# Delta-rule attention: VectorE work moved between levels and state, gate products later, eight tiles a turn, and an earlier norm in the window attention

## The chip, the cores and the metric

One core of a Trainium2 chip. The time is the device time of one execution in microseconds; the median of several runs counts.

## The reference

Input `x` of (32, 256, 128), four blocks one after the other, each added to its input after a layer norm: a gated delta-rule attention, a top-1 mixture of experts, a window attention (16 heads, window 64), and a full attention with a top-2 mixture of experts. The change lies in the first and in the third. What the first computes, for 16 heads of 64:

```
qkvz = x @ W_in                     # q, k, v, z
qkv  = silu(conv4(q, k, v))         # causal depthwise taps, 4 of them
beta = sigmoid(b);  g = -exp(A_log) * softplus(a + dt_bias)
q = l2norm(q) / 8;  k = l2norm(k)
def step(S, (q, k, v, g, b)):       # over the tokens of a sequence
    S = S * exp(g)
    S = S + outer(k, (v - k @ S) * b)
    return S, q @ S
y = scan(step, 0, ...)
y = norm_w * y * rsqrt(mean(y*y) + 1e-6) * silu(z)
return y @ W_o
```

The third: `softmax(q k^T / sqrt(8)) v` over the 64 keys that end at each token, then `@ Wo`.

## The kernel before, in words

**Tiles of the delta loop.** A tile holds 64 tokens of each of two sequences (128 rows, 16 heads). A sequence pair takes four tiles (`STEPS`), 16 pairs make 64 tiles. The loop runs 16 turns of `U = STEPS` tiles; every engine has its own queue of instructions, written out by hand per tile, and the engines meet through semaphores. In a tile's queue stand the work of tile t and, ahead of it, parts of the tiles t+1 and t+2.

**Inside a tile.** The scan is done in blocks: a triangular system over the 64 tokens is inverted by doubling, in the levels 0 to 5. At each level TensorE computes `a.l.0` and `a.l.1` (two halves of eight heads, `join_a`), VectorE masks each into `yb` (or `T`, or `last`), TensorE computes `t.l.0`, `t.l.1` (`join_t`), and ScalarE writes the result into `T`; `join_tt` transposes it and ScalarE writes `TT`. Beside them, in the same levels, the previous tile's right-hand sides are solved: products `r1` to `r4` and `o` (`solve` on TensorE, `correct` on VectorE, each in two halves). `T` has to begin with the identity's odd columns (a copy at the end of `first_level`), and `TT` with the masked transposes of the two halves (the two instructions of `first_level`).

**Banks.** TensorE's results go to eight banks in three rings: `proj` (two banks: v1, z0, z1, k0, k1, v0 in each tile), `to_act` (four, emptied by ScalarE) and `to_dve` (two, emptied by VectorE). A ring is filled and emptied in the fixed order of its list of names (`act_slot`, `dve_slot`); a fill waits until the bank's use before has been emptied. In `to_dve` the order around a tile's end is `kq.0` to `kq.3`, `out`, `a.0.0`, `a.0.1`; in the levels `a.l.0, r.0, a.l.1, r.1`; after them `s.0, s.1, sq` (the last without `s` in the first tile of a sequence).

**Gates.** `taps` are the projections with the convolution's taps (four matmuls of 512 columns a chunk); `gate_tap` the z projections, z1 in two halves of 256 columns. ScalarE takes a tanh of each, VectorE's `silu` finishes it (`k2`, `v2`, `z2`). The z products read `hTz`, a copy that GpSimd makes of the tile's rows (line 1485) when z1 is complete; `h_to_sbuf` on ScalarE overwrites those rows for the tile t+2 and waits for that copy (`kept_ready`). The queries have their convolution on GpSimd (`convolve`), a tanh on ScalarE (`tanh_q`), `silu_q` on VectorE (line 1523), then `squares_q` on ScalarE and `query_squares` on TensorE (line 954: sixteen matmuls of sixteen columns). `scale_k` (line 1534) multiplies k by its norm; TensorE transposes it (line 971). GpSimd's `gate_o` (line 1433) multiplies o by the gate z, after z1's silu.

**State.** From the second tile of a sequence on, TensorE forms the state's increment (`state`, line 1120), VectorE adds it (line 1664), and TensorE multiplies k and q with the state (`from_state`, line 1134). The first tile of a sequence skips all three, and GpSimd clears the state after the last (`state_past`).

**End of a tile** (`decayed`): the k transposes, the k1 taps, the products of k and q (line 1002), the turn of the gated output (`turn_y`, with `scale_z` on VectorE before it), `project_out` (line 983), the first two v0 taps of the next tile's work; VectorE ends with `first_level` and `add_out` (line 1552), which empties `out`.

**Window attention.** 32 sequences, two tiles each (`t` = 0, 1), four tiles in a body of the loop. VectorE: `normalize_out`, `tops`, `maxima`, `add_out`, then for t = 0 `values` and `norm_h` (line 3250, the norm of the sequence two ahead), for t = 1 `keys`. TensorE begins t = 1 with `turn_h` (line 2981), which needs that norm, and `turn_back` (line 3087), which needs the one bank of the ring `to_dve_win`.

Of the kernel before, what the change touches and what calls it, by code (L numbers as in the profile page):

```python
# [21 lines left out]
TPB = 2  # L22
NB = 2
# [702 lines left out]
def delta_attention(nc, c, w, x_all, mr, gates, decay_rows, turns, sendings):  # L726
# [10 lines left out]
    U = STEPS  # L737
    N = turns * U
    HALF = P // 2

# [6 lines left out]
    def dve_slot(t):  # L747
# [4 lines left out]
        state = t > 0  # L752
# [9 lines left out]
    with ExitStack() as ctx:  # L762
# [70 lines left out]
        kd_ready = signal("kd_ready", U - 1)  # L833
# [4 lines left out]
        rhs_ready = signal("rhs_ready", U - 1)  # L838
        S_ready = signal("S_ready", U - 1)
# [45 lines left out]
        def kd_of(b, t):  # L885

            return kd_ready.sem, kd_ready.at(b, t % U + 1 + t // U * (U - 1))
# [30 lines left out]
        def _(pe):  # L918
# [88 lines left out]
            def decayed(b, t):  # L1007
# [4 lines left out]
                done = 2 if t > 0 else 0  # L1012
# [140 lines left out]
            with pe.Fori(0, turns) as b:  # L1153
                for t in range(U):
# [6 lines left out]
                    for l in range(1, LEVELS):  # L1161
                        step = f"r{l}" if l < 5 else "o"
                        for G in range(2):
# [9 lines left out]
                            if l == 4:  # L1173
                                gate_tap(b, f"z{G}", 0 if G == 1 else None)
                        if l == LEVELS - 1:
                            actb.was_done(pe, b, t, "h")
                            taps(b, shifted[t % 2], "k0", 0, 4)
                            if t > 0:
                                state(b, t)
# [7 lines left out]
                        if l == 4:  # L1187
                            turn_h(b, t + 2, "h")
                            gate_tap(b, "z1", 1)
# [3 lines left out]
                    if t > 0:  # L1193
# [17 lines left out]
        def _(act):  # L1211
# [8 lines left out]
            def h_to_sbuf(b, f, name, kept=True):  # L1220
# [4 lines left out]
                lead = blank[:, :, :] if f % U == 0 else by_seq(shifted[1 - f % TPB][:, LEAD, :])[:, :, BS - LEAD:]  # L1225
# [84 lines left out]
            def right_side(b, t):  # L1310

                if t == 1:
                    proj.was_done(act, b, t - 1, "v1")
                else:
                    act.wait_ge(rhs_ready.sem, rhs_ready.at(b, max(t - 1, 0)))
# [58 lines left out]
        def _(pool):  # L1374
# [75 lines left out]
            def state_past(b, t):  # L1450

                lone_wait(pool, dveb.full.sem, dveb.full.at(b, dveb.uses.at(t, "qs.1")), pool_passed)
                if t == U - 1:
# [6 lines left out]
            def decayed(b, t):  # L1460
                gate_o(b, t)
                if t != U - 2:
                    f = bass.ds(b * U + t + 1, 1) if t >= 0 else slice(0, 1)
                    if t > 0:
# [9 lines left out]
                if t > 0:  # L1474
                    state_past(b, t)
# [16 lines left out]
        def _(dve):  # L1492
# [61 lines left out]
            def decayed(b, t):  # L1554
                actb.was_done(dve, b, t, "k.1")
                if t != U - 2:
# [19 lines left out]
                first_level(b, t + 1)  # L1576
                add_out(b, t)

            def first_level(b, f):

                dve.wait_ge(mb_ready.sem, mb_ready.at(b, NHB * (f + 1)))
                for s in range(NB):
                    dve.tensor_tensor(TT[f % 2][of(s), :, of(s)], mTb[of(s), :, of(s)],  # L1583
                                      c["mask0"][of(s), :].unsqueeze(1).to_broadcast([BS, H0, BS]), ALU.mult
                                      ).then_inc(tt_ready.sem, 1)
                dve.tensor_copy(T[:, :, 1:P:2], c["identb"][:, 1:P:2].unsqueeze(1).to_broadcast([P, H0, HALF]))

            def correct(b, t, step, half):
# [7 lines left out]
                elif t != 1:  # L1596
# [26 lines left out]
            sum_squares_o(0, -1)  # L1623
            decayed(0, -1)
            with dve.Fori(0, turns) as b:
                for t in range(U):
# [6 lines left out]
                    for l in range(1, LEVELS):  # L1633
                        step = f"r{l}" if l < 5 else "o"
                        for G in range(2):
# [7 lines left out]
                            else:  # L1643
# [4 lines left out]
                                        [P, 8, NB, n]), ALU.mult).then_inc(dveb.done.sem, 1)  # L1648
                            correct(b, t, step, G)
# [4 lines left out]
                        if l == 4:  # L1654
# [1902 lines left out]
```

## Time and profile before

| what | value |
|---|---|
| three runs | 6077.84 us median, 6057.86 to 6098.86 |
| the profiled execution | 6087.45 us, span of its instructions 6085.7 us |
| busy in the span | PE 5156.0 us (85%), DVE 3611.1, ACT 2854.3, POOL 2789.0 |
| delta loop | about 445 to 3450 us |
| window attention | about 3950 to 4690 us |

PE is TensorE, DVE VectorE, ACT ScalarE, POOL GpSimd, SP SyncE; times in microseconds unless marked ns. In a row of the timeline stand the start, the duration, the engine, the line of the kernel, the operation, result and operands, and how many instructions are merged; in brackets the idle time of the engine before it and what ended it.

### The profile page before, as it was taken

What the parts mean: (1) busy time and instruction counts of PE and PEld (TensorE: products, weight loads), DVE (VectorE), ACT (ScalarE), POOL (GpSimd) and SP (SyncE); (2) the same over time, 40 slices, a digit from 0 to 9 for tenths busy, and PEclk for the clock granted to TensorE, in tenths of its full rate; (3) what the DMA queues carried; (4) which work ended last, traced back from release to release, by engine and by line L of the source; (5) the groups of instructions that cost most, each with busy time, mean ns of one, the idle gap of its engine ahead of it and who ended that gap; (6) DMA issues with size and microseconds to landing.
All of it is one profiled execution on the core that took longest, in us unless ns stands there. A gap on an engine that the chain in (4) does not pass through costs nothing. (4 is left out here: it accounts for less than half of the span.)

```text
span 6085.7 us, 206341 instructions
## 1 busy us (share of the span) xinstructions
PE 5156.0 (85%) x78381; PEld 3866.5 (64%) x78382; DVE 3611.1 (59%) x6984; ACT 2854.3 (47%) x5746; POOL 2789.0 (46%) x3045
## 2 busy tenths in 40 slices
PE   4899999999999999999999776688887899994496
PEld 3666666666666666666666555566665666663496
DVE  6666666666666666666666664544444666664443
ACT  1555555555555555555555413333332455451175
POOL 5766666666666666666666533400001000005453
PEclk9999999999999999999999988899898999995598
DMA  3000000000000000000000103200000000001124
GB/s 111 20 25 25 24 25 25 23 24 23 25 25 24 25 24 25 24 25 25 24 25 25 39 20 65 66 1 0 0 0 2 1 0 0 0 0 54 36 70 128
DMA packets 126297, 167.29 MB, mean 27 GB/s; under 512 B 33016, under 2 KB 110880, under 8 KB 123052
## 3 DMA queue, kind: packets, MB, share of 16 engines
q1 hardware_dynamic: 94924, 123.07, 6.7%
q0 software_dynamic: 14080, 26.64, 1.3%
q10 hardware_dynamic: 16640, 8.39, 0.7%
q8 instruction: 469, 7.68, 0.5%
q14 instruction: 184, 1.51, 0.1%
HBM read 118.84 MB, written 105.69 MB: 37 GB/s over the span
## 5 line engine op out<-in xcount | busy, mean ns | idle before, releaser
L934 PE MATMUL bank<-wc,shifted 128*128 128x512 f32 (+1 forms) x2344 | 1055.9, 570 | 19.0 <-issue 15.7
L1324 ACT ACTIVATE TT<-bank 128x512 bf16<-128x512 f32 x640 | 374.0, 595 | 540.7 <-PE bank L1060 289.4
L934 PEld LDWEIGHTS bank<-wc,shifted 128*128 128x128 f32 x2344 | 403.6, 194 | 299.3 <-issue 287.0
L1411 POOL TENSOR_TENSOR qa<-qa,qt 128x512 f32<-128x512 f32 x390 | 487.7, 1272 | 34.8 <-POOL qt L1406 34.8
L1406 POOL TENSOR_TENSOR qt<-qp,cq 128x256 f32<-128x256 f32 x780 | 474.6, 639 | 23.2 <-POOL qa L1411 23.2
L1089 PE MATMUL bank<-X,kqe 64*64 64x64 f32 x12480 | 447.1, 221 | 24.7 <-DVE rb L1593 19.6
L1640 DVE TENSOR_TENSOR yb<-bank,masks 128x512 bf16<-128x512 f32 x512 | 352.0, 687 | 185.6 <-PE bank L1041 185.6
L1089 PEld LDWEIGHTS bank<-X,kqe 64*64 64x64 f32 x12480 | 399.7, 134 | 71.1 <-issue 52.5
L1324 ACT ACTIVATE T<-bank 128x512 bf16<-128x512 f32 x512 | 287.1, 595 | 252.4 <-PE bank L1053 250.4
L3280 DVE TENSOR_REDUCE mxp_full<-bank_full 128x2 f32<-128x512 f32 x524 | 325.7, 685 | 108.7 <-PE bank_full L3029 108.7
L1041 PEld LDWEIGHTS bank<-T,mTb 128*128 128x128 bf16 x5120 | 202.7, 97 | 253.1 <-ACT T L1324 81.1
L1791 POOL IOTA ids_l1m<- 128x128 int32 x1 | 0.2, 244 | 754.0 <-POOLq L3497 754.0
L2791 POOL MEMSET ob<- 128x128 f32 x1 | 0.2, 204 | 738.5 <-POOLq L2904 738.5
L1041 PE MATMUL bank<-T,mTb 128*128 128x64 bf16 x5120 | 258.8, 193 | 85.0 <-ACT T L1324 48.0
L1433 POOL TENSOR_TENSOR z<-z,o_rows 128x1024 f32<-128x1024 f32 x66 | 155.0, 2349 | 349.7 <-DVE z L1512 349.7
L1447 POOL TENSOR_SCALAR_AFFINE_SELECT kqe<-kqe 128x512 f32<-128x512 f32 x260 | 171.5, 660 | 312.8 <-DVE kqe L1568 283.6
L3198 ACT ACTIVATE pr_full<-bank_full 128x512 f32<-128x512 f32 x516 | 266.4, 603 | 93.5 <-PE bank_full L3058 93.5
L1240 ACT ACTIVATE th<-bank 128x512 f32<-128x512 f32 x391 | 232.2, 594 | 47.3 <-PE bank L934 34.8
L3277 DVE TENSOR_REDUCE mxp_win<-bank_win 128x4 f32<-128x508 f32 x264 | 163.0, 681 | 145.1 <-PE bank_win L3020 145.1
L1593 DVE TENSOR_TENSOR rb<-v,bank 128x512 bf16<-128x512 f32 x260 | 178.1, 685 | 116.1 <-PE bank L1089 116.1
L1583 DVE TENSOR_TENSOR TT<-mTb,mask 64x1024 bf16<-64x1024 bf16 x130 | 125.6, 966 | 204.3 <-ACT mTb L1289 202.3
L1217 ACT ACTIVATE X<-bank 128x512 f32<-128x512 f32 x262 | 142.3, 595 | 194.7 <-PE bank L1079 169.2
(547 smaller groups left out, 12974.1 us busy)
## 6 DMA issues: line engine op xcount, KB each, us to landing
sent_l0f<-blank_l0f SPq DMA_DIRECT2D x64, 528.0 KB
sent_l1m<-blank_l1m SPq DMA_DIRECT2D x64, 528.0 KB
xin<-sent_l1m SPq DMA_DIRECT2D x139, 66.0 KB
taken_l1m<-back_l1m SPq DMA_DIRECT2D x16, 512.0 KB, 8.7
xin<-sent_l0f SPq DMA_DIRECT2D x75, 66.0 KB
x_sb<-in_L_attn_x_dram SPq DMA_DIRECT2D x32, 128.0 KB, 2.9
cw_stage<-in_L_attn_conv_w_dram SPq DMA_DIRECT2D x4, 1024.0 KB, 6.5
x_rows<-x_sb ACTq DMA_DIRECT2D x8, 512.0 KB, 11.8
```

Of the source, the lines that this page charges most:

```text
L934: mm = pe.matmul(bk[:, cols], src[:, j, :], w["wc"][:, j, at * 512 + cols.start:at * 512 + cols.stop], start=(j == 0), stop=(j == TAPS - 1 ...
L1041: mm = pe.matmul(bk[:, i * HALF:(i + 1) * HALF], mTb[:, hh, :], left(T[:, hh, :], l), start=True, stop=True)
L1089: mm = pe.matmul(bk[of(s), i * D0:(i + 1) * D0], a[of(s), hh, :], X[of(s), hh, :], start=True, stop=True)
L1240: nc.scalar.activation(th[:, n % 2, :], proj.banks[n % 2][:, :], ACT.Tanh, scale=1.0 if ch[0] == "v" else 0.5).then_inc(th_ready.sem, 1)
L1324: nc.scalar.activation(dst, bk[:, :].rearrange("p (h a u) -> p h a u", h=8, u=1 << l), ACT.Copy).then_inc(actb.done.sem, 1)
L1406: ins = pool.tensor_tensor((qt if n else qa)[:, H, of(s)], qp[:, H, at:at + BS], tap, ALU.mult)
L1411: ins = pool.tensor_tensor(qa[:, H, :], qa[:, H, :], qt[:, H, :], ALU.add)
L1447: pool.affine_select(out=v, in_=v, compare_op=ALU.not_equal, fill=1.0, base=-s * BS, pattern=[[0, HALF_H], [-1, BS]], channel_multiplier=1 ...
L1593: ins = dve.tensor_tensor(rb[:, hs, :], v2[:, hs, :], bk, ALU.subtract)
L1640: dve.tensor_tensor(group(yb, G), bk[:, :].rearrange("p (a n) -> p a n", n=HALF), c["masks"][:, l, :].unsqueeze(1).to_broadcast([P, 8, HAL ...
L3198: nc.scalar.activation(pr[0:KEYS, u % 2, i, :], bk[0:KEYS, :], ACT.Exp, scale=SCALE).then_inc(st.done.sem, 1)
L3280: dve.tensor_reduce(mxp[:, 2 * first:2 * first + 2, at], bk[:, :].rearrange("p (s k) -> p s k", s=2), AX, ALU.max).then_inc(sc.done.sem, 1)
```

## The change

In the delta loop: (1) a turn has eight tiles, two sequence pairs, with all conditions on the tile's place in its sequence rewritten (`goes_on`, `carried`); the loop has 8 turns. (2) The first half of `first_level` stands before `add_out` and the second after it; the copy of T's odd columns becomes a step of its own, `odd_columns`. (3) `silu_q` moves from behind level 4 to behind level 5; `scale_k` and `odd_columns` follow it, ahead of the state's addition. (4) v0's and v1's silu move from behind level 3 into level 4, each between the mask and the correction of its half. (5) The gate product z0 moves from level 4's first half to its second, z1's first half to where its second half was, and the second half into level 5. In the window attention, for t = 0, `norm_h` stands before `add_out`, and before `values`.

```diff
-    U = STEPS
+    U = 2 * STEPS
     N = turns * U
+    def goes_on(t):
+        return t > 0 and t % STEPS > 0
+    def carried(t):
+        return t // STEPS * (STEPS - 1) + t % STEPS
...
@@ TensorE, levels
                             if step:
                                 solve(b, t, step, G)
-                            if l == 4:
-                                gate_tap(b, f"z{G}", 0 if G == 1 else None)
+                            if (l, G) == (4, 1):
+                                gate_tap(b, "z0")
+                            if (l, G) == (LEVELS - 1, 0):
+                                gate_tap(b, "z1", 1)
                         if l == LEVELS - 1:
                             actb.was_done(pe, b, t, "h")
                             taps(b, shifted[t % 2], "k0", 0, 4)
-                            if t > 0:
+                            if goes_on(t):
                                 state(b, t)
...
                         if l == 4:
                             turn_h(b, t + 2, "h")
-                            gate_tap(b, "z1", 1)
+                            gate_tap(b, "z1", 0)
...
@@ VectorE, end of a tile
                 product(3)
-                first_level(b, t + 1)
+                first_level(b, t + 1, 0)
                 add_out(b, t)
+                first_level(b, t + 1, 1)

-            def first_level(b, f):
+            def first_level(b, f, s):
                 dve.wait_ge(mb_ready.sem, mb_ready.at(b, NHB * (f + 1)))
-                for s in range(NB):
-                    dve.tensor_tensor(TT[f % 2][of(s), :, of(s)], ...)
+                dve.tensor_tensor(TT[f % 2][of(s), :, of(s)], ...)
+
+            def odd_columns():
                 dve.tensor_copy(T[:, :, 1:P:2], c["identb"][:, 1:P:2]...)
...
@@ VectorE, levels
+                            if l == 4:
+                                if G == 0:
+                                    dveb.was_done(dve, b, t, "r3.1")
+                                silu(b, f"v{G}", v2)
                             correct(b, t, step, G)
...
-                        if l == 4:
-                            silu_q(b, t + 1)
-                        if l == 3:
-                            dveb.was_done(dve, b, t, "r3.1")
-                            silu(b, "v0", v2)
-                            silu(b, "v1", v2)
-                    if t > 0:
-                        dve.wait_ge(S_ready.sem, S_ready.at(b, t - 1))
+                    silu_q(b, t + 1)
+                    scale_k(b, t)
+                    odd_columns()
+                    if goes_on(t):
+                        dve.wait_ge(S_ready.sem, S_ready.at(b, carried(t - 1)))
                         for s in range(NB):
                             ...
                     squares_by_token(b, t + 1)
-                    scale_k(b, t)
                     sum_squares_o(b, t)
...
@@ window attention, VectorE
+            def norm_next(b, u):
+                if u == 0:
+                    dve.wait_ge(scales_ready.sem, scales_ready.at(b, 1))
+                norm_h(b, u // TPB + 2, am_use(u - 1, "hT") if u else 4)
...
                     maxima(b, 0)
+                    if window and t == 0:
+                        norm_next(b, u)
                     add_out(b, u, u)
                     if t == 0:
                         values(b, 1 - p)
-                        if u == 0:
-                            dve.wait_ge(scales_ready.sem, scales_ready.at(b, 1))
-                        norm_h(b, turn + 2, am_use(u - 1, "hT") if u else 4)
+                        if not window:
+                            norm_next(b, u)
...
-        delta_attention(..., tiles // STEPS, sendings)
+        delta_attention(..., tiles // (2 * STEPS), sendings)
```

## Rows read from the trace of the kernel before

**Rows 1.** Busy time by engine over the delta loop, with granted clock (PEclk).
```profile
445.00:3450.00 3005.00, 2754.84 (x46947) 2013.64 (x46944) 1971.85 (x2896) 1659.49 (x2994) 1963.74 (x2076) 0.99 0.08 24
```

**Rows 2.** Waits of TensorE, 500 to 3400 us: total, times, longest.
```profile
PE bank L1029 <- DVE x_sb L1552: 51.6, 42, 1.3
```

**Rows 3.** Timeline of TensorE: front of a tile, then front of a turn.
```profile
2124.68 1.88 PE L934 MATMUL bank<-wc,shifted 128*128 128x512 f32 x4
...
2130.58 0.40 PE L1041 MATMUL bank<-T,mTb 128*128 128x64 bf16 x8
...
2229.35 1.95 PE L934 MATMUL bank<-wc,shifted 128*128 128x512 f32 x4 [1.36 <-issue]
...
2233.88 0.40 PE L1041 MATMUL bank<-T,mTb 128*128 128x64 bf16 x8
```

**Rows 4.** Timeline of all engines, levels 4 and 5 and state of one tile.
```profile
2147.99 0.54 POOL L1485 COPY x_sb<-shifted 128x128 f32<-128x128 f32 x1 [0.34 <-PE bank L961]
...
2148.90 0.22 ACT L1226 ACTIVATE hT<-blank_lead 128x6 f32<-128x6 f32 x1
...
2151.58 0.59 ACT L1240 ACTIVATE th<-bank 128x512 f32<-128x512 f32 x1
...
2152.88 0.68 DVE L1512 SCALAR_TENSOR_TENSOR z<-th,bank 128x512 f32<-128x512 f32 x1
2153.73 2.35 POOL L1433 TENSOR_TENSOR z<-z,o_rows 128x1024 f32<-128x1024 f32 x1 [5.20 <-DVE z L1512]
...
2157.01 1.29 DVE L1664 TENSOR_TENSOR S<-S,bank 128x512 f32<-128x512 f32 x2 [3.45 <-PE bank L1120]
...
2157.76 0.95 PE L954 MATMUL bank<-pick,sqT 128*128 128x16 f32 x7 [0.22 <-DVE S L1664]
```

**Rows 5.** The three moved VectorE steps: one line's ns (min/median/max), two of the timeline.
```profile
L1523 DVE SCALAR_TENSOR_TENSOR qa<-qt,qa x130: 683/691/1077, 156.9 to 3427.6; 128x512 f32<-128x512 f32 x130
...
2159.85 1.22 DVE L1534 TENSOR_TENSOR k<-k,rs 128x1024 f32<-128x1024 f32 x1
...
2126.80 1.04 DVE L1586 COPY T<-identb 128x1024 bf16<-128x1024 bf16 x1
```

**Rows 6.** VectorE beside GpSimd: timeline at two places, and one line's ns.
```profile
2123.30 1.90 POOL L1457 TENSOR_TENSOR S<-S,gate_past_all 128x1024 f32<-128x1024 f32 x1
...
2124.68 1.07 DVE L1583 TENSOR_TENSOR TT<-mTb,mask 64x1024 bf16<-64x1024 bf16 x1 [3.11 <-ACT mTb L1289]
...
L1583 DVE TENSOR_TENSOR TT<-mTb,mask x130: 682/999/1068, 179.9 to 3456.9; 64x1024 bf16<-64x1024 bf16 x130
...
47.77 5.95 POOL L298 TENSOR_TENSOR wc<-win_stage,cw_stage 128x512 f32<-128x512 f32 x4
...
48.02 5.79 DVE L526 TENSOR_SCALAR gate_h<-x_sb,mr 128x128 f32 x4
```

**Rows 7.** Timeline of TensorE, state's place in a sequence's first tile.
```profile
2054.50 1.94 PE L954 MATMUL bank<-pick,sqT 128*128 128x16 f32 x16
...
2058.00 1.09 PE L971 MATMUL bank<-ident,k 128*128 128x128 f32 x8 [1.12 <-DVE k L1534]
```

**Rows 8.** Busy time and clock: after query squares; two turns of the window attention.
```profile
2107.40:2110.80 3.40, 3.40 (x67) 2.58 (x67) 3.37 (x4) 2.16 (x4) 2.17 (x2) 0.51 0.05 10
...
4170.15:4190.97 20.82, 18.34 (x381) 13.25 (x381) 9.75 (x21) 7.35 (x15) 0.00 (x0) 1.00 0.00 0
...
4213.26:4238.41 25.15, 22.65 (x380) 16.02 (x381) 9.76 (x21) 7.35 (x15) 0.00 (x0) 0.80 0.00 0
```

**Rows 9.** Window attention: one wait, line 2981's first and last start, two timeline rows.
```profile
PE bank_win L2981 <- DVE h_win L3250: 46.1, 32, 1.6
...
L2981 PE MATMUL bank_win<-ident,h_win x64: 272/323/470, 3965.3 to 4665.5; 128*128 128x128 f32 x64
...
4212.07 0.55 DVE L3264 COPY va_win<-bank_win 127x384 f32<-127x384 f32 x1
...
4213.59 1.06 PE L3087 MATMUL bank_win<-ident,oT_win 128*128 128x128 f32 x4
```

## What was predicted

> **What bounds the kernel now.** I read the busy time by stretches first. The delta loop (from 445 to 3450 us) takes half the span; in it TensorE is busy for 2755 of 3005 us at a granted clock of 0.99, no other engine for more than 1972 us [rows 1]. So TensorE sets the pace, and this change takes no work from it: what can be won is its idle time. The waits of TensorE name that: the largest item is 51.6 us before line 1029 (the level-zero product of the second half), released by VectorE's `add_out`, 42 times of some 1.23 us [rows 2]; the turn's own back edge shows as a pause "issue" of 1.36 us [rows 3]. Then the timeline of single tiles shows the order of events around each moved instruction. All times of the tail below are in the clock of the tile from 2126 to 2178 us, one of the 48 tiles that carry state; the other 16 start a sequence and skip it.
>
> **Front of a tile: gain.** Level zero's second half fills a bank that `add_out` must free. Today VectorE does both halves of `first_level` and the copy of the odd columns before it. From the first v0 tap to the first product of level 1 TensorE takes 2130.58 - 2124.68 = 5.90 us; at the start of a turn, where the pause of 1.36 us let VectorE catch up, 2233.88 - 2229.35 = 4.53 us [rows 3]. After the change only one half (about 1 us) stands ahead of `add_out`, which then ends near 2126.0, before TensorE comes to line 1029 at 2126.6; the rest of `first_level` and the two level-zero masks end by 2128.4, before 2129.2, when level 1 would read T. So 1.37 us goes at six of eight fronts. The front inside the longer turn loses the back edge: at least its 1.36 us, with what it delays about 1.5. That front loses no stall of its own, since it had none. Per turn of eight 6 x 1.37 + 1.5 = 9.7, x 8 turns = **78 us gained**; bounds 60 (48 x 1.23) and 80.
>
> **Level 4 and 5: nothing gained.** v0 and v1 between the masks and the corrections put r4's first half 0.7 us later; its bank is the one that r4's second half fills, so TensorE, which has lost the z0 product as filler there, waits some 0.5 + 0.7 us. z0 after r4 and z1's second half after `o.0` fill holes at level 5 instead. Followed instruction by instruction, the k0 taps start about 0.2 us later than before, which is part of the delays below; bounds -0.9 (both holes filled for nothing) and +0.7.
>
> **The end of z1 moves a chain.** GpSimd copies `hTz` only when the z1 product is complete (copy at 2147.99, released by that product); ScalarE's `h_to_sbuf`, in its queue ahead of both tt.4 columns and the tanh of z1, waits for that copy (2148.90; tanh of z1 at 2151.58) [rows 4]. Today the wait is hidden behind the tanh of z0. With the second half of z1 after `o.0` the product comes 2.7 later and the copy ends at 2151.2. From ScalarE's first copy to the tanh it is 2.68 us today, with a wait for TensorE of some 0.6 in it, so 2.05 then: the tanh runs from 2153.3 to 2153.9. So z1's silu on VectorE starts at 2153.93 in place of 2152.88: **1.05 us later**.
>
> **What now stands between z1 and the state.** Before, VectorE was idle for 3.45 us between z1's silu and the state's addition, and TensorE's query squares (2157.76) wait for the first addition to free a bank, 0.75 us after it starts [rows 4]. Into that gap go `silu_q` (two instructions of 0.69 that overlap by 0.09: 1.29), `scale_k` (1.22) and the odd columns (1.04 in the rows) [rows 5]: 3.55 us into 3.45, and 1.05 of the gap are gone already. Without any more the addition starts at 2157.8, the squares at 2158.56: 0.8 us late.
>
> **VectorE and GpSimd hold each other.** z1's silu also releases GpSimd's gate product (2.35 us, both inputs in SBUF) [rows 4]. In the trace, a VectorE mask at 2124.68 beside a GpSimd product that ran until 2125.20 took 1.07 us, where the fastest of its line takes 0.68; early in the kernel four VectorE scalings of only 128x128 took 5.79 us beside four GpSimd products of 5.95 us, in step with them [rows 6]; and `silu_q` itself took 1.08 once [rows 5]. The two take turns by whole instructions. So I expect: first half of `silu_q` to 2155.2, the gate product to 2157.4, second half of `silu_q` to 2157.95, `scale_k` to 2159.2, odd columns (0.6 when not held: 1.04 less the 0.44 that GpSimd still ran) to 2159.8, the addition from 2159.7, the squares at 2160.45: **2.7 us late**. What `scale_k` no longer delays afterwards (the sums of o) returns 0.13, since ScalarE's squares of o start only when the query squares end. 48 x 2.57 = 123 us lost; without the hold 48 x 0.67 = 32.
> The Trainium skill (SBUF — State Buffer, section "Who interferes with whom") states that a VectorE instruction with two SBUF inputs and a GpSimd instruction that reads SBUF exclude each other for the whole instruction. By that rule the sum is the one with the full hold; by the 0.52 us alone that the rows show for such a pair of lines (2124.68 to 2125.20) it would be -78 + 25 + 57 x 0.52 + 8 - 56 = -71, 6007 (the terms are those of rival 1).
>
> **Tiles without state.** The squares there wait for ScalarE's square of `qa`, which follows `silu_q`: its second half ends at 2157.95 - 101.67 = 2056.3 in the clock of the tile shown, the square at 2057.4, against 2054.50 today: 2.9 late. In return k is ready in time, and the 1.12 us before the k transposes goes [rows 7]; the transposes start at 2059.75 for 2058.00, and behind them I find 1.7 us late at the z transposes too. 16 x 1.7 = 27 lost (without the hold 0.4 gained each, 7 in all).
>
> **Clock.** In one state tile of the turn the granted clock fell to 0.51 (the 1.2 GHz level) from 2107.4 to 2110.8, after TensorE had passed the last join, the short wait and the sixteen-column squares [rows 8]; the mean of 0.99 over the loop [rows 1] leaves room for about one such fall in each of the 16 turns. What TensorE does in 3.4 us at half speed costs at most 1.7; since some of it fills waits, I take 1.2. With a pause of 2.7 us at just that place I expect more falls. The nearest rows are the window attention's, where a turn takes 20.82 us at full clock and 25.15 when the clock is down behind its pause of 1.44 [rows 8]: its 31 turns from first to last take 700 us [rows 9], 55 more than 31 x 20.82, so at least 55 / 4.33 = 13 of them had such a fall. 13 of 31 is 26 of 64 tiles; between that and all 64, less 16, lie 10 to 48 more, 12 to 58 us; I take 29 of them, **35 lost**, with 0 as the lower bound.
>
> **Eight tiles a turn** beyond the back edge: the same instructions are fetched once each, SyncE's loads and blanks keep their places and run beside; nothing taken.
>
> **Window attention.** 32 waits of `turn_h` for `norm_h`, 46.1 us [rows 9]. With the norm right behind the maxima, while TensorE still multiplies the values, the pause goes; but `turn_back`, next in its queue, needs the bank that `values` frees at 4212.62, so it starts at 4212.68 instead of 4213.59: 0.91 x 32 = 29 gained. `add_out` comes behind the two norms and frees its bank, as I follow it, just ahead of the values. Of the 55 us by which the clock lengthens these turns, the shorter pause may keep all or none; I take half, 27. **56 gained**, bounds 29 and 84.
>
> **The sum.** -78 + 123 + 27 + 35 - 56 = +51 us. The profiled execution took 6087.45 us (span 6085.70), 9.6 above the median of the three runs, 6077.84. 6087.45 + 51 = 6138, and on the median's scale **6129**. About 1% (61 us) is what a measurement of this kernel can tell from no change.
>
> **Rivals.**
> (1) Not slower: VectorE isn't held by the gate product. Place: the second half of `silu_q`. The tail then costs 32 - 7, the front gives 78, the window 56, and the pause of 0.8 brings no more falls of the clock: -109, about 5969. For: no row shows these two lines side by side. Against: rows 6. Each us of hold costs 57 (125 over 2.2); with the clock's 35 growing alongside (16 a us), the change is slower than before from about 1.5 us of hold on.
> (2) The hold is there, the clock stays up in the delta loop and is restored in the window attention: -78 + 150 - 84 = -12, about 6066. For: most tiles of today can have no fall after the same squares, with a mean of 0.99.
> (3) The clock stays down longer after 2.9 us of idling, as in the window attention (4.3 a fall): 64 falls of some 2.5 us in place of 35 add 125: 6254.
> (4) The change doesn't do what it says at the front: something else holds line 1029, the T columns for instance; then 78 shrinks towards 11 (the back edges), 6196. Against: at the turn's start, with VectorE level, no wait is shown.
>
> **How the numbers follow.** Forecast 0.52 (6066 to 6181: the clock at 0 to 58, the window at 84 to 29), rival 1 0.19, rival 2 0.17, rivals 3 and 4 together 0.12. Slower by over 1% (over 6139): nearly half of the forecast, 0.24, and rivals 3 and 4, 0.36; faster by over 1% (below 6017): rival 1 and the lower edge of rival 2, 0.21; within: 0.43. The range leaves out the outer parts of rivals 1 and 3: 5980 to 6215.
>
> **What the profile after would show.** Right: no wait of line 1029 for VectorE, the gap of the front 4.5 us; z1's silu about 1 us later; one of the `silu_q` pair, or `scale_k`, stretched to 2 us or more beside the gate product; a wait of line 954 of 2 to 3 us released by the state's addition, or by ScalarE's square in tiles without state; seven back-edge pauses where fifteen were; more stretches at half clock there; `turn_h` in the window stage without a wait, line 3087 with one near 0.6. Wrong: `silu_q` at 1.3 us throughout (rival 1), or z1's silu not later, which gives back 1 us in each tile.

## The result, and the profile after

The changed kernel took 6148.75 us (median of 4 runs, 6148.12 to 6170.52), the kernel before 6088.35 beside it (four runs, 6057.86 to 6098.90): ratio 1.0116, 95% interval 1.0070 to 1.0162. That is 60 us slower; the forecast was 51 slower, 6129. The profiled execution has a span of 6144.5 us where the one before had 6085.7, 58.8 more.

**Where the time went.** The spans of the stages can be read from the first and last start of one line each (the output projection, the two stages' turn of h). The delta loop takes 3458.4 us, 150.3 more; the window attention, from its first `turn_h` to its last, 657.2, 81.9 less. The stages that nothing touches differ too: the first mixture of experts +6.0, the full attention +12.5, the last stage -31.6, the start +4.1. So +51 was nearly met by two larger numbers of opposite sign, and these are what has to be explained.

First the stretches that answer to [rows 1] (stretch, its length, busy us and count by engine, granted clock of TensorE, DMA share, GB/s) and the two window stages (before, then after):

```profile
445.00:3450.00 3005.00, 2733.91 (x44657) 2013.86 (x44656) 1976.81 (x2762) 1594.86 (x2863) 1841.12 (x1995) 0.95 0.07 23
4086.80:4744.00 657.20, 597.19 (x12181) 430.91 (x12181) 315.28 (x676) 231.72 (x480) 14.95 (x16) 0.99 0.00 0
2038.00:2044.00 6.00, 5.98 (x85) 4.41 (x86) 3.60 (x6) 2.52 (x4) 1.02 (x3) 0.73 0.03 8
```
```profile
3926.40:4665.50 739.10, 655.22 (x12181) 467.45 (x12182) 316.12 (x678) 235.96 (x481) 14.92 (x16) 0.90 0.00 0
```

In the delta loop the clock is 0.95 for 0.99, in the window attention 0.99 for 0.90. The third row is one tile right after its query squares: 0.73. Summed over slices of 4 us (length x 2 x (1 - granted clock)), the delta loop was at the 1.2 GHz level for 68 us before and for 354 after. In both, 14 of these come as the loop runs out. The other 54 came in 16 places before, each behind the query squares of a state tile; the other 340 after lie at the query squares of all 64 tiles.

TensorE's waits of the delta loop (500 to 3400 us) and of the window attention, which answer to [rows 2] and [rows 9]: what waited, for whom, us in total, times, longest.

```profile
PE bank L962 <- DVE S L1678: 100.9, 41, 2.5
PE bank L962 <- ACT sqT L1269: 31.7, 13, 2.5
...
PE bank L942 <- issue: 8.1, 7, 1.6
```
```profile
PE bank_win L3100 <- DVE va_win L3277: 23.1, 32, 0.7
PE bank_win L2994 <- DVE h_win L3263: 22.5, 1, 22.5
```

No wait of level zero for `add_out` is left (51.6 us before). The query squares (line 962, 954 before) wait 2.46 us in each state tile for the state's addition, and as long for ScalarE's square where a tile has no state. In the window attention the 32 waits of `turn_h` are gone; one at the stage's start is left, and `turn_back` (line 3100) waits 0.72 instead.

The tail of one state tile, which answers to [rows 4 to 6], and a front ahead of it, which answers to [rows 3] (timeline: start, duration, engine, line, operation, result and operands, count, and in brackets the idle time before and who ended it; TensorE, then VectorE, then GpSimd, then TensorE at a tile without state):

```profile
2004.11 1.88 PE L942 MATMUL bank<-wc,shifted 128*128 128x512 f32 x4
2005.83 0.64 PE L1037 MATMUL bank<-identb,mTb 128*128 128x64 bf16 x16
...
2008.57 0.40 PE L1049 MATMUL bank<-T,mTb 128*128 128x64 bf16 x8
...
2030.20 3.70 PE L942 MATMUL bank<-wc,shifted 128*128 128x512 f32 x8
2033.83 1.16 PE L1128 MATMUL bank<-X,kd 64*64 64x64 f32 x64
2034.92 0.64 PE L1079 MATMUL bank<-TT,last 128*128 128x64 bf16 x16
2038.02 1.96 PE L962 MATMUL bank<-pick,sqT 128*128 128x16 f32 x16 [2.46 <-DVE S L1678]
```
```profile
2031.56 0.69 DVE L1522 SCALAR_TENSOR_TENSOR z<-th,bank 128x512 f32<-128x512 f32 x1 [0.58 <-ACT th L1250]
2032.17 3.45 DVE L1533 SCALAR_TENSOR_TENSOR qa<-qt,qa 128x512 f32<-128x512 f32 x2
2035.54 1.21 DVE L1544 TENSOR_TENSOR k<-k,rs 128x1024 f32<-128x1024 f32 x1
2036.68 0.72 DVE L1598 COPY T<-identb 128x1024 bf16<-128x1024 bf16 x1
2037.30 1.27 DVE L1678 TENSOR_TENSOR S<-S,bank 128x512 f32<-128x512 f32 x2
```
```profile
2032.41 2.66 POOL L1443 TENSOR_TENSOR z<-z,o_rows 128x1024 f32<-128x1024 f32 x1 [3.48 <-DVE z L1522]
```
```profile
2145.45 1.79 PE L962 MATMUL bank<-pick,sqT 128*128 128x16 f32 x12 [2.40 <-ACT sqT L1269]
```

The `silu_q` pair takes 3.45 us for 1.29. Its first half is done by about 2032.86 and the second ends at 2035.62, 0.55 behind the end of GpSimd's gate product (2032.41 + 2.66 = 2035.07): the second half waits for what is left of that product. `scale_k`, the copy and the state's addition follow without a gap, and 0.72 after the addition's start the squares. The front runs from 2004.11 to 2008.57, 4.46 us (5.90 before).

**The delta loop by stretches of a tile.** Each of the 63 tiles between the second and the last query squares can be cut at the start of five lines. The means, in us (47 tiles with state, 16 that begin a sequence, by the tile whose squares open the cut):

| stretch | before, state | after, state | before, no state | after, no state |
|---|---|---|---|---|
| query squares to k transposes | 7.25 | 8.80 | 3.50 | 3.36 |
| k transposes to output projection | 9.88 | 9.84 | 12.30 | 12.72 |
| output projection to level 1 | 7.64 | 6.45 | 7.55 | 6.25 |
| level 1 to k0 taps | 21.59 | 21.64 | 21.60 | 21.64 |
| k0 taps to next squares | 5.08 | 7.43 | 5.59 | 7.82 |

The last line mixes two kinds of next squares: in state tiles 5.59 became 7.82, in tiles without state 4.00 became 6.55 to 6.64. Times their counts the lines give -77 for the front, +3 for the levels, +146 for the squares' delay and +75 behind them: 148 of the 150.

### The profile page after: what moved, and what is told of

It is laid out like the page before. It is cut to its first block and busy times, and to the rows that moved or that the text cites. A ratio compares the mean times of both kernels' runs of the same rounds, so it can differ in the third digit from the quotient of the medians.

```text
span 6144.5 us, 206165 instructions
## 1 busy us (share of the span) xinstructions
PE 5232.7 (85%) x78381; PEld 3945.9 (64%) x78382; DVE 3724.5 (61%) x6984; ACT 2861.1 (47%) x5746; POOL 2746.2 (45%) x3045
## 5 line engine op out<-in xcount | busy, mean ns | idle before, releaser
L942 PE MATMUL bank<-wc,shifted 128*128 128x512 f32 (+1 forms) x2344 | 1077.4, 580 | 11.4 <-issue 8.1
L942 PEld LDWEIGHTS bank<-wc,shifted 128*128 128x128 f32 x2344 | 416.0, 200 | 303.9 <-issue 289.6
L962 PE MATMUL bank<-pick,sqT 128*128 128x16 f32 x1040 | 182.8, 322 | 162.0 <-DVE S L1678 118.2
L962 PEld LDWEIGHTS bank<-pick,sqT 128*128 128x128 f32 x1040 | 176.1, 264 | 170.5 <-DVE S L1678 124.0
L1443 POOL TENSOR_TENSOR z<-z,o_rows 128x1024 f32<-128x1024 f32 x66 | 172.2, 2609 | 241.8 <-DVE z L1522 241.8
L1593 DVE TENSOR_TENSOR TT<-mTb,mask 64x1024 bf16<-64x1024 bf16 x130 | 112.0, 862 | 206.9 <-ACT mTb L1299 204.9
```

The source lines that it names most:

```text
L942: mm = pe.matmul(bk[:, cols], src[:, j, :], w["wc"][:, j, at * 512 + cols.start:at * 512 + cols.stop], start=(j == 0), stop=(j == TAPS - 1 ...
L962: mm = pe.matmul(bk[:, 0:H0], sqT[:, pr, :], pick[:, at:at + H0], start=(pr == 0), stop=(pr == PAIRS - 1))
```

## The experiments

The two moves that should gain came first, each alone in the kernel before.

**Window norm alone (e1).**

```diff
                     maxima(b, 0)
+                    if window and t == 0:
+                        norm_next(b, u)
                     add_out(b, u, u)
...
```

> The kernel before with only the norm of the window attention moved ahead of add_out. Theory: the stage from the first turn_h of its body to the last shortens by what the changed kernel shows there, 700 to about 620 us, because the 1.44 us pause goes and the clock stays at 2.4 GHz; total about -80 us against the kernel before, 6005 to 6012. Rival (only the pause is won, the clock has another cause): -29 us, about 6058. Second rival (the norm's new place delays add_out or values and the gain in the changed kernel came from elsewhere): within 10 us of before. It also tells whether the last mixture-of-experts stage, 32 us shorter in the profile of the changed kernel, varies without being touched.

5990.43 us, ratio 0.9854 (0.9808 to 0.9900). The stage takes 657.2 us, to the tenth what the changed kernel shows, at the same clock and with the same wait in place of `turn_h`'s:

```profile
3925.10:4582.30 657.20, 597.14 (x12181) 430.92 (x12181) 315.31 (x676) 231.70 (x480) 14.92 (x16) 0.99 0.00 0
```
```profile
PE bank_win L3087 <- DVE va_win L3264: 23.1, 32, 0.7
```

So the theory holds: 82 us, of which 46.1 - 23.1 = 23 are pause and the rest clock. The stage behind it, untouched, took 587.0 us here and 619.5 in the profile of before, so such a difference isn't the change's. In that profile a ScalarE copy of the last stage (`hT`, line 2471) keeps TensorE waiting 45.4 us, in that of the changed kernel 14.8, with the same code; the kernel before took 6047 to 6103 us over all its runs.

**Front alone (e3).**

```diff
-                first_level(b, t + 1)
+                first_level(b, t + 1, 0)
                 add_out(b, t)
+                first_level(b, t + 1, 1)
+                odd_columns()
...
```

> The kernel before with only the front split: the first half of first_level ahead of add_out, the second half and the copy of the odd columns behind it; four tiles a turn as before, all else in place. Theory: line 1029 no longer waits (1.23 us, 42 of the trace's window), the stretch from the output projection to level 1 goes from 7.69 to 6.25 us at three of four fronts, as in the changed kernel; 48 x 1.44 = 69 us less, about 6019, if the copy of the odd columns still ends before level 1 reads T. Rival: the copy (1.04 us in the trace) now ends late, level 1 waits 0.5 to 1 us for T at every front, and only 69 - 64 x 0.75 = 21 us are won, about 6067; then odd_columns has to leave this place for the front to gain.

6026.42 us, ratio 0.9882 (0.9831 to 0.9932); the delta loop takes 3253.5 us, 54.5 less. The front is 6.24 us, the levels 21.59: the copy of the odd columns does not come late, the rival falls. The fronts alone give 47 x 0.98 + 16 x 1.31 = 67; 12 go back because the clock falls in more tiles (squares to k transposes 7.50 for 7.25, 125 us at half clock for 68). The pause before the squares is 0.22 us in both, so its length alone doesn't tell how often the clock falls.

**Eight tiles a turn alone (e2)** (the rewriting of the conditions, nothing else).

```diff
-    U = STEPS
+    U = 2 * STEPS
...
```

> The kernel before with only the turn of eight tiles. Theory: eight back edges less, each a pause of 1.36 us and 0 to 0.2 more, 11 us in all, which runs of this spread hardly tell; in the trace 7 pauses of the reason issue in front of the v0 taps in place of 15, and, where a back edge is gone, a front like the others (7.69 us from the output projection to level 1, since add_out is late there again) in place of 7.4 to 7.8, so that even these 11 us may not show. Rival (a longer body costs in itself): any stretch of a tile longer by 0.2 us or more in most tiles, 15 us or more lost.

6094.08 us, ratio 1.0015 (0.9989 to 1.0040), the delta loop 3308.9 for 3308.1. TensorE's pauses of the reason issue fell from 14 to 7 between 500 and 3400 us (14.5 to 8.1 us), and the waits for `add_out` rose in their place (51.6, 42 times, before):

```profile
PE bank L1037 <- DVE x_sb L1560: 59.8, 49, 1.6
```

A back edge and the wait for `add_out` are the same time told twice; the edge can only be won once the front no longer waits.

**The gate product behind scale_k (e4).** This takes away what makes the two engines meet, and leaves TensorE's work as it is.

```diff
             def gate_o(b, t):
                 if t >= 0:
                     ...
+                if 0 <= t < U:
+                    pool.wait_ge(k_ready.sem, k_ready.at(b, t + 2))
                 pool.tensor_tensor(z2[:, :, :], z2[:, :, :], o[:, :, :], ALU.mult)
...
-                    scale_k(b, t)
                     odd_columns()
+                    scale_k(b, t)
```

> The changed kernel with GpSimd's gate product made to wait for scale_k, and odd_columns ahead of scale_k; VectorE's and TensorE's work and order are otherwise the same. Theory (the two engines hold each other): the silu_q pair takes 1.3 us in place of 3.45, the state's addition starts some 2 us sooner, the pause before the query squares shrinks from 2.46 to 0.5 to 0.8 us; 64 x 1.8 = 115 us less, and if the clock's 64 falls come from that pause, 60 to 95 more: 5940 to 6035. Rival (silu_q is slow for another reason, or the chain through z1 and k0 makes the pause): silu_q stays near 3.4 us or the pause stays near 2.4, and the time within 15 us of 6149. If the hold only moves to scale_k's successor (the state's addition beside the gate product), the addition shows it: 2 us or more in place of 0.69 each.

5947.37 us, ratio 0.9771 (0.9735 to 0.9806): 201 us less than the changed kernel. One tail:

```profile
1970.17 0.69 DVE L1524 SCALAR_TENSOR_TENSOR z<-th,bank 128x512 f32<-128x512 f32 x1 [0.58 <-ACT th L1250]
1970.77 1.29 DVE L1535 SCALAR_TENSOR_TENSOR qa<-qt,qa 128x512 f32<-128x512 f32 x2
...
1972.61 1.21 DVE L1546 TENSOR_TENSOR k<-k,rs 128x1024 f32<-128x1024 f32 x1
...
1973.74 1.27 DVE L1680 TENSOR_TENSOR S<-S,bank 128x512 f32<-128x512 f32 x2
...
1973.97 2.36 POOL L1445 TENSOR_TENSOR z<-z,o_rows 128x1024 f32<-128x1024 f32 x1 [6.43 <-DVE k L1546]
1974.47 1.99 PE L962 MATMUL bank<-pick,sqT 128*128 128x16 f32 x16 [0.31 <-DVE S L1680]
```

The pair is back at 1.29 us, the pause before the squares at 0.31, and the delay of 2.23 us has become 0.08 (5.67 for 5.59). The state's addition, which now lies beside the gate product, keeps its 1.27 for two and the gate product its 2.36: an addition with one input from a bank and one from SBUF isn't held. Of the 205 us by which the delta loop is shorter, 63 x 2.15 = 135 are the delay; the rest is the clock's (142 us at half clock for 354).

**silu_q back behind level 4 (e5)**, all else as changed.

```diff
+                        if l == 4:
+                            silu_q(b, t + 1)
...
-                    silu_q(b, t + 1)
                     scale_k(b, t)
                     odd_columns()
```

> The changed kernel with silu_q back behind level 4; scale_k and odd_columns stay ahead of the state's addition. Theory: VectorE's first instruction after z1's silu goes ahead of the gate product (as silu_q's first half does in the changed kernel), so scale_k takes 1.2 us, and the odd columns come beside the gate product. If a copy with one SBUF input and a broadcast is not held, the addition is in time: pause before the squares 0.3 us, about 5950. If it is held like silu_q, it takes some 2.5 us, the pause stays at 1.3 to 2 us, and the time is 6040 to 6110. Either way the tiles without state have their squares in time (ScalarE's square no longer comes behind a held silu_q), 2.2 us sooner.

5968.57 us, ratio 0.9818 (0.9774 to 0.9863). The time is nearer to the first branch (5950), 70 us below the second (6040 to 6110), yet the second's mechanism is the one that the rows show:

```profile
768.85 0.69 DVE L1522 SCALAR_TENSOR_TENSOR z<-th,bank 128x512 f32<-128x512 f32 x1 [0.58 <-ACT th L1250]
769.45 1.22 DVE L1544 TENSOR_TENSOR k<-k,rs 128x1024 f32<-128x1024 f32 x1
769.70 3.19 POOL L1443 TENSOR_TENSOR z<-z,o_rows 128x1024 f32<-128x1024 f32 x1 [3.48 <-DVE z L1522]
770.59 2.89 DVE L1598 COPY T<-identb 128x1024 bf16<-128x1024 bf16 x1
...
773.38 1.26 DVE L1679 TENSOR_TENSOR S<-S,bank 128x512 f32<-128x512 f32 x2
774.10 1.07 PE L962 MATMUL bank<-pick,sqT 128*128 128x16 f32 x8 [1.26 <-DVE S L1679]
```

`scale_k` goes first and GpSimd waits for its end (3.19 us for 2.35); then the copy of the odd columns waits for GpSimd (2.89 us for 0.72). So a bf16 copy with one SBUF input is held as well. The pause is 1.26 us in state tiles; in tiles without state the squares are in time again (4.00). The clock follows: 7.91 us from squares to k transposes for 8.80. The second branch was priced too high: half the delay in the state tiles, all of it in the others and part of the clock came back, 164 us of the delta loop.

**Gate products z0 and z1 back in their places (e6)**, all else as changed.

```diff
-                            if (l, G) == (4, 1):
-                                gate_tap(b, "z0")
-                            if (l, G) == (LEVELS - 1, 0):
-                                gate_tap(b, "z1", 1)
+                            if l == 4:
+                                gate_tap(b, f"z{G}", 0 if G == 1 else None)
...
-                            gate_tap(b, "z1", 0)
+                            gate_tap(b, "z1", 1)
```

> The changed kernel with the gate products z0 and z1 where they stood before, all else as changed. Theory: the hold stays (silu_q's pair 3.4 us), but the chain through hTz and h_to_sbuf is 1.05 us shorter, so the stretch from the k0 taps to the query squares goes from 7.82 to about 6.8 us: 64 us less, and less of the clock's loss with a pause of 1.4 us, 10 to 40: 6045 to 6085. Rival (z1's silu is not on the path, or the holes of levels 4 and 5 cost what it gains): that stretch within 0.2 us of 7.82 or the levels longer by as much, 6135 to 6155.

6163.19 us, ratio 1.0129 (1.0095 to 1.0163). From the k0 taps to the squares 7.82 became 7.15, so the chain through z1 is on the path, with 0.67 us and not 1.05. But the levels grew from 21.64 to 23.12:

```profile
PE bank L969 <- DVE v L1520: 98.4, 108, 0.9
```

z0's product fills the `proj` bank that v0's silu empties, z1's the one that v1's empties. With the silu of v at level 4 and the gate products in their old places, TensorE waits 0.91 us twice in each tile. The rival is nearer (its upper end is 6155): its second condition came, the levels longer by more than the shorter chain gains. The two moves of the change belong together.

**The pause filled (e8).** In the changed kernel, TensorE's last eight products of each tile are issued ten times into the same bank.

```diff
-                for i in range(8):
+                for i in list(range(8)) * (10 if G else 1):
```

> The changed kernel with TensorE's last products of the second half (eight per tile, line 1079) issued ten times over into the same bank, about 2 us of work that changes no result, laid into the pause before the query squares. Theory (the clock falls because TensorE idles there): the pause shrinks to 0.3 to 0.5 us with the squares at the same moment, the granted clock stays at 1.00 in most tiles, and the 1.1 to 2.7 us that the stretch from squares to k transposes has over 6.86 us goes: 60 to 95 us less, 6055 to 6090, though the work is more. Rival (the clock falls because of the sixteen-column squares and what follows them, not of the pause): 64 falls as before, the time 6149 or up to 20 more.

6097.44 us, 51 less than the changed kernel although it does more; the ratio to the kernel before is 1.0013 (0.9986 to 1.0041). The delta loop takes 3369.5 us, 89 less, with the squares at the same moment (7.84 us after the k0 taps for 7.82):

```profile
936.26 1.16 PE L1128 MATMUL bank<-X,kd 64*64 64x64 f32 x64
937.36 2.74 PE L1079 MATMUL bank<-TT,last 128*128 128x64 bf16 x88
940.48 1.74 PE L962 MATMUL bank<-pick,sqT 128*128 128x16 f32 x14 [0.38 <-DVE S L1678]
```

105 us at half clock in place of 354, in 27 of the 64 places: it is the idling, and not the squares behind it, that brings most of the falls, and those that went cost about 89 us. The changed kernel's own trace says the same: 24 of its 64 falls begin ahead of the first of the squares, while TensorE idles; with the pause filled none begins sooner than 1.8 us behind that instruction's start. The total moved by less than the loop since other stages were longer in this profile, the window attention by 34 (below) and the first mixture of experts by 25.

**The two mendings together (e9)**: the kernel with the gate product behind `scale_k`, and the last products issued twice, 0.24 us into the 0.31 that is left.

```diff
-                for i in range(8):
+                for i in list(range(8)) * (2 if G else 1):
```

> The kernel of e4_gate_after_k with the last products of the second half issued twice, some 0.24 us of work into the 0.3 us that TensorE still idles ahead of the squares. In e4 the clock still falls in about half of the tiles (142 us at half clock in the delta loop, 68 in the kernel before). Theory (it is idling at this place that brings the falls): they become rarer, the stretch from squares to k transposes is 6.74 us in most state tiles, up to 40 us less than e4. Rival (with a pause this short the falls follow something else, the sixteen-column squares for instance): as many falls as in e4 within 5, and its time within 10 us.

5925.15 us, ratio 0.9749 (0.9714 to 0.9783). The median is 22 less than without the fill, but the intervals of the two ratios overlap; the trace is clearer. The delta loop is 3212.6 us for 3253.3, the shortest of all, with 20 us at half clock for 142 (14 of them as it runs out) and the stretch behind the squares 6.79 us for 7.63. In this kernel a pause of 0.31 us at this place went with a fall in 38 of the 64 places, and with 0.24 of it filled 2 were left. What decides in which tiles a pause is followed by a fall stays open: the pause of 0.22 us brought 16 falls in the kernel before and 33 with the front alone (e3).

**The same fill in the kernel before, alone (e12).**

> The kernel before with only the last products of the second half issued twice, 0.24 us of work per tile in the pause of 0.34 us ahead of the query squares. Theory (the falls of the clock at this place come from that idling): the 16 falls of the delta loop (68 us at half clock) go, each worth 1.1 to 1.2 us: 18 us less in the delta loop, 3290, which the medians of runs with this spread may just show. Rival (those falls follow the squares or the tile without state): 16 falls, delta loop 3305 to 3312.

6054.65 us, ratio 0.9973 (0.9948 to 0.9998); delta loop 3298.6. Neither theory: in the state tiles all 16 falls are gone, and the stretch behind the squares is 6.87 us for 7.25, 18 us in all; but 10 falls have come in the tiles without state, behind their other pause, where the squares also start 0.23 us later (4.24 for 4.00). 9 us are won. Why falls came there was not tested. One such tile, with its pause of 1.12 us; the clock falls behind it:

```profile
824.01 1.94 PE L954 MATMUL bank<-pick,sqT 128*128 128x16 f32 x16
825.79 0.59 PE L991 MATMUL bank<-rows_m,rows_w 118*128 118x512 bf16 x2
827.51 1.61 PE L971 MATMUL bank<-ident,k 128*128 128x128 f32 x8 [1.12 <-DVE k L1534]
```

**Only the two gaining moves, with the fill (e11)**: the kernel before, the window norm, the split of the front, the last products twice; nothing else of the change.

> The kernel before with only two moves of the change, the norm of the window attention (as in e1) and the split of the front (as in e3), and the last products of the second half issued twice (as in e9); four tiles a turn, silu_q, scale_k, the silu of v and the gate products where they were. Theory (all that the change can win is in these two moves; the rest is worth nothing once its loss is mended): delta loop about 3253 us (e3) less some 30 that the clock had taken there, 3215 to 3230, window stage 82 shorter: 5910 to 5930, the same as e9 within 10. Rival (the other moves win something that the hold had covered, for instance the waits of level 1 to 5 or k in time in the tiles without state): slower than e9 by 15 us or more, in the stretch from level 1 to the k0 taps or behind the squares.

5896.71 us, ratio 0.9732 (0.9679 to 0.9785): the lowest median, but not told from the mended change (0.9714 to 0.9783). Its delta loop, 3231.1 us, is 19 longer than that of the mended change. 13 of it lie in the tiles without state (squares to output projection 16.13 us for 15.29, x 16), where k is late here, and 12 in the fronts of state tiles (6.70 us for 6.44), where the turn of four tiles keeps its back edges; the levels and the tails give some back. So the rival has a point: the other moves, the longer turn among them, win those 19 us once the hold is gone and the front no longer waits. In the profile its sum is lower all the same, by 19 us, because its window attention takes 657.1 us where that of the mended change takes 687.8, with code that is the same, and its first mixture of experts is 12 shorter.

## Why the prediction was right

The direction, the order of the terms and the sum came out; two terms were mis-sized, both of the clock, and in opposite directions. Forecast and measured, in us:

| term | forecast | measured |
|---|---|---|
| front | -78 | -77 |
| levels 4 and 5 | +0.2 a tile | +0.05 a tile, 3 |
| tails with state | 48 x 2.57 = +123 | 48 x (2.23 - 0.12) = +101 |
| tails without state | +27 | 16 x (2.59 - 1.04) = +25 |
| clock in the delta loop | +35 | about +98 (what the others leave of 150) |
| window attention | -56 | -82 |
| untouched stages | 0 | -10 |

In the tails with state, 2.23 is what the squares are late (7.82 for 5.59 us after the k0 taps), and 0.12 is what comes back behind them at full clock: 6.74 us to the k transposes in e4, e8 and e9, where the kernel before has 6.86.

**Front: right.** The half of `first_level`, `add_out`, the other half and the masks run from 2004.12 to 2007.62, as worked out from [rows 3]; the front alone shows the same 6.24 us. Rival 4 falls. The back edges are not worth anything by themselves (e2); with the split front they bring what lies between its 67 and the 77.

**Levels: right, for half a reason.** That nothing would be gained was right; that the gate products' move was what paid for v's later silu was not seen. Without it the levels cost 1.48 us more a tile.

**The z1 chain: right, a third too long.** z1's silu starts 1.36 us behind the k0 taps (0.71 before): 0.65 later, and 0.67 came back when the products went back; forecast 1.05.

**The hold: shown.** The second half of `silu_q` ends only behind the gate product; with the product elsewhere the delay of 2.23 us shrinks to 0.08. Rival 1 falls, and its price stands as the other side of it: it forecast 5969 for the case without a hold, and the kernel in which the two no longer meet took 5947, though by other terms (a delay of 0.08 us for 0.8, and about 85 us in the window attention for 56). The forecast of the delay, 2.7, exceeds the measured 2.23 mostly by the 0.4 of the z1 chain. The Trainium skill (SBUF — State Buffer, section "Who interferes with whom") names the lock between a VectorE instruction with two SBUF inputs and a GpSimd instruction that reads SBUF, to which the 3.45 us agree; that page also puts a VectorE copy in its two-port mode under the lock, to which the 2.89 us of the copy agree; in which mode this copy ran no trace shows. That whoever issues first goes first shows in 3.19 us of the gate product behind `scale_k`.

**Tiles without state: right in sum.** The squares are 2.59 us late (6.59 for 4.00), where 2.9 was worked out from [rows 7] with the hold. Behind them 1.04 comes back at full clock where 1.2 was expected: from squares to output projection 15.80 us before and 14.76 in the tiles of e8 in which the clock stays up, whose squares are as late. In the changed kernel itself the clock eats that and more (16.09 in the mean).

**The clock: right in kind, mis-sized twice.** The step "I take 29 of them, 35 lost" failed in its size: falls came in all 64 tiles, not in 16 + 29, and they last longer, 340 / 64 = 5.3 us for some 3.4 in [rows 8]. The cost by removal is 89 us (e8), with 27 falls still there. The forecast had that as rival 3 (all 64, and longer), at 160 for the clock: too much. Rival 2, by which the clock stays up in the delta loop, falls. The step "I take half, 27" failed as well: all of the 55 us came back, for the stage is at 0.99 throughout. The pause that `turn_back` keeps, 0.72 us in 20, does not bring the clock down there, while 0.31 us before the sixteen-column squares went with a fall in over half of the tiles (e4).

That 6129 came so close to 6149 is in part luck, since the errors largely cancel: 63 too little on the clock's loss, 26 too little on the window's gain, 22 too much in the tails with state. What stays open is why a fall lasts some 3.4 us in some tiles and 6.8 in others (in state tiles the k transposes then start 7.9 to 8.1 or 9.3 to 9.6 us behind the squares), and what makes the window attention, with the norm moved, 654 to 657 us in most kernels and 688 to 692 in two, of which pauses at the loop's seam (below) are 20.

## What to carry to other kernels

An idle gap of VectorE is only free for an instruction that GpSimd's work in that gap does not hold: before something is moved into a gap, look at what GpSimd runs there, and count what is left of its duration where both take all their inputs from SBUF, as `silu_q` and the copy did here. One more wait on GpSimd's side, with two steps of VectorE swapped, turned this change from 60 us slower into 138 faster. A pause of TensorE costs more than its length if the clock falls behind it, so price a new pause by the falls of a place where that is already seen in every turn, and test it with a filler of products that change nothing. And change an order together with what it depends on: the later silu of v was only free because the products that use its banks went later too.

## What the runs showed of the hardware

- A bf16 copy of 128x1024 with one SBUF input was held by GpSimd's product (2.89 us for 0.72), and an f32 addition of a bank to SBUF was not (1.27 for two beside a product of 2.36).
- Eight more matmuls of 64 columns a tile, in a pause of 0.31 us, raised the granted clock of a loop of 3.2 ms from 0.98 to 1.00 and made it 41 us shorter (3253.3 to 3212.6).
- The body of the window attention, unchanged, showed seven pauses of about 2.9 us at the loop's seam (19.8 us in all in e8, 20.1 in e9) in the two kernels whose delta loop has the longer turn with more products in it, and none of that length in the others; no experiment looked for the cause. The row is e9's:

```profile
PE bank_win L3102 <- issue: 20.1, 7, 3.2
```
